# Flamingo block: columns of c and x loaded and scaled on GpSimd from the ninth head on

### Which function is being tuned?

```python
# x, ctx: (16, 256, 512) f32; 32 heads of 8 channels
x = x + tanh(g_xattn) * xattn(ctx, ctx, layernorm(x), ssm_kernel, D, 8)
x = x + tanh(g_ffn)   * ffn(layernorm(x), gate_up_packed, ..., down_scales)

def xattn(k, v, q, ssm_kernel, D, head_dim):      # k = v = ctx
    kv = einsum('bhil,bhjl->bijhl', k_, v_)       # 8 x 8 products of channels of one head
    y = irfft(rfft(kv, n=2*L) * rfft(ssm_kernel, n=2*L))[..., :L]   # causal convolution along L
    out = y + kv * D
    return einsum('bijhl,bhil->bjhl', out, q_)

def ffn(x, ...):                                  # 512 -> 2 x 1408 -> 512, 4-bit weights, scales per 128
    h = silu(x @ w_gate.T) * (x @ w_up.T)
    y = h @ w_down.T
    return y / sqrt(mean(y * y) + 1e-6)
```

### Which lines change?

For heads 0 to 7 nothing changes in what is computed where, apart from small shifts in the list. From head 8 on, `scale_rows`, `turn_c`, `take_c`, `make_q`, `turn_q` and `take_q` are gone. The host supplies c and x a second time, as columns already laid out with the repeat; SyncE loads them (`load_c_cols`, `load_q_cols`) as such. The three factors of each row (32 over c's power of two, the scale and the shift of x) are written to a small array in HBM (`store_factors`) and read back onto all partitions (`read_factors`); GpSimd multiplies the columns of c by one, and multiplies and shifts the columns of x by the two others. The rows of c and x are still loaded, for the peak and the moments, and for the sum with x.

```diff
+TURNED = 8
...
+TURNING = [(2, "scale_rows", 1), (6, "turn_c", 1), (7, "take_c", 1), (8, "pairs", 1, 0), (10, "pairs", 1, 1),
+           (11, "high", 1, 0), (11, "make_q", 1), (12, "low", 1, 0), (13, "high", 1, 1), (15, "turn_q", 1),
+           (15, "low", 1, 1), (16, "take_q", 1)]
+LOADING = [(0, "read_factors", 1), (2, "load_q_cols", 1), (5, "scale_c", 1), (7, "pairs", 1, 0), (9, "pairs", 1, 1),
+           (10, "high", 1, 0), (12, "high", 1, 1), (12, "low", 1, 0), (14, "low", 1, 1), (16, "scale_q", 1)]
+LOADING_AHEAD = [(14, "load_c_cols", 2), (20, "store_factors", 2)]
...
-           (18, "scalars", 2), (21, "turn_out", 0)]
+           (17, "conv", 0, 3, 3), (18, "weigh", 0, 3), (19, "sum", 0, 3), (19, "scalars", 2), (21, "turn_out", 0)]
...
+        factor_rows = nc.dram_tensor("factor_rows", [2, 3, P], F32, kind="Internal").ap()
...
+        col_factors = sb("col_factors", [P, 3, 2, EXT], F32)
...
             def load_c(head):
-                wait(sp, c_turned, head - 1)
+                if head < 2 + TURNED:
+                    wait(sp, c_turned, head - 1)
+                else:
+                    sp.wait_ge(c_peak, head - 1)
...
+            def load_c_cols(head):
+                sp.wait_ge(pairs_ready, 4 * head)
+                sp.dma_start(c_cols[:, :, :], ctx_columns[head]).then_inc(c_cols_loaded, 16)
+
+            def load_q_cols(head):
+                sp.wait_ge(z_filled, (head - 1) * LB * 3)
+                sp.dma_start(q_cols[:, head % 2], x_columns[head]).then_inc(q_cols_loaded[head % 2], 16)
+
+            def store_factors(head):
+                sp.wait_ge(q_affine, head + 1)
+                sp.wait_ge(c32_ready, head + 1)
+                sp.dma_start(factor_rows[head % 2].rearrange("k p -> p k"), small(head, C32, 3),
+                             allow_slow_non_contiguous=True).then_inc(factors_out, 16)
+
+            def read_factors(head):
+                sp.wait_ge(factors_out, 16 * (head - TURNED + 1))
+                sp.wait_ge(q_cols_ready, 2 * head)
+                first = factor_rows[head % 2:head % 2 + 1, 0, :]
+                everywhere = bass.AP(tensor=first.tensor, offset=first.offset, ap=[[0, P], [HALF, 6], [1, HALF]])
+                again = bass.AP(tensor=first.tensor, offset=first.offset, ap=[[0, P], [HALF, 6], [1, EXT - HALF]])
+                factors = col_factors[:, :, :, :].rearrange("p k h c -> p (k h) c")
+                sp.dma_start(factors[:, :, 0:HALF], everywhere).then_inc(factors_in, 16)
+                sp.dma_start(factors[:, :, HALF:EXT], again).then_inc(factors_in, 16)
...
+            def everywhere(kind):
+                a = [list(pair) for pair in col_factors[:, kind].ap]
+                return bass.AP(tensor=col_factors[:, kind].tensor, offset=col_factors[:, kind].offset,
+                               ap=[a[0], [0, LB], a[1], a[2]])
+
+            def scale_c(head):
+                pool.wait_ge(c_cols_loaded, 16 * (head - TURNED + 1))
+                pool.wait_ge(factors_in, 32 * (head - TURNED + 1))
+                cols = c_cols[:, :, :].rearrange("p (b h) c -> p b h c", h=2)
+                pool.tensor_tensor(cols, cols, everywhere(0), ALU.mult).then_inc(c_cols_ready, 2)
+
+            def scale_q(head):
+                pool.wait_ge(q_cols_loaded[head % 2], 16 * (head // 2 - (TURNED + 1 - head % 2) // 2 + 1))
+                cols = q_cols[:, head % 2].rearrange("p (b h) c -> p b h c", h=2)
+                pool.tensor_tensor(cols, cols, everywhere(1), ALU.mult).then_inc(q_scaled, 1)
+                pool.wait_ge(q_scaled, head - TURNED + 1)
+                pool.tensor_tensor(cols, cols, everywhere(2), ALU.add).then_inc(q_cols_ready, 2)
...
                 dve.reciprocal(small(head, CREC), small(head, CPOW)).then_inc(c_recip, 1)
+                dve.wait_ge(c_recip, n + 1)
+                dve.tensor_scalar(small(head, C32), small(head, CREC), 32.0, None, ALU.mult).then_inc(c32_ready, 1)
```

More of the change, by code:

```diff
@@ L99 @@
 WINDOWS.append(WINDOWS[-1] + HEAD_TICKS)
[L102 to L108, removed]
-          (18, "scalars", 2), (21, "turn_out", 0)]
+WINDOW = [(0, "add_attention", -1), (0, "load_taps", 1), (0, "conv", 0, 0, 0), (1, "load_c", 2),
+          (1, "weigh", 0, 0), (3, "load_x", 2), (3, "sum", 0, 0), (3, "norm_scalars", -1),
+          (4, "normalise", -1), (4, "conv", 0, 1, 0), (5, "conv", 0, 1, 1), (6, "weigh", 0, 1),
+          (7, "sum", 0, 1), (7, "turn_x", -1), (8, "x_high", -1), (8, "conv", 0, 2, 0),
+          (9, "conv", 0, 2, 1), (9, "x_low", -1), (10, "conv", 0, 2, 2), (11, "weigh", 0, 2), (12, "sum", 0, 2),
+          (14, "conv", 0, 3, 0), (15, "conv", 0, 3, 1), (15, "stats", 2), (16, "conv", 0, 3, 2),
+          (17, "conv", 0, 3, 3), (18, "weigh", 0, 3), (19, "sum", 0, 3), (19, "scalars", 2), (21, "turn_out", 0)]
@@ L110 @@
 for _n in range(2, HEADS + 1):
     _wide = WINDOWS[_n + 1] - WINDOWS[_n] if _n < HEADS else HEAD_TICKS
-    for _at, _stage, _shift, *_rest in WINDOW:
+    _stages = (WINDOW + (TURNING if _n + 1 < TURNED else LOADING)
+               + (LOADING_AHEAD if _n + 2 >= TURNED else []))
+    for _at, _stage, _shift, *_rest in sorted(_stages, key=lambda stage: stage[0]):
         _own = _n + _shift
@@ L169, in wait, with flamingo_block @@
         eng.wait_ge(sem, count)
-def flamingo_block(nc, x, ctx, g_xattn, g_ffn, taps, skip, gu_packed, gu_scales, dn_packed, dn_scales,
+def flamingo_block(nc, x, ctx, x_columns, ctx_columns, g_xattn, g_ffn, taps, skip, gu_packed, gu_scales, dn_packed, dn_scales,
                    identity, out):
@@ L204, in flamingo_block @@
         bn = sb("bn", [P, 2, 6], F32)
-        head_small = sb("head_small", [P, 4, 17], F32)
+        head_small = sb("head_small", [P, 4, 18], F32)
+        col_factors = sb("col_factors", [P, 3, 2, EXT], F32)
         tap_factor = sb("tap_factor", [P, HEADS], F32)
@@ L258, in h_at @@
             return (odd_high, odd_low)[part][:, c, rows]
-        PEAK, CPOW, CREC, MEAN, VAR, VE, RS, QS, QB, RF, MEAN2, VAR2, VE2, RS2, QB2, NEG, NEG2 = range(17)
+        PEAK, CPOW, CREC, MEAN, VAR, VE, RS, C32, QS, QB, RF, MEAN2, VAR2, VE2, RS2, QB2, NEG, NEG2 = range(18)
         (MINUS_HALF, TANH_X, TANH_F, MAX_W, MAX_D, PEAK_W, PEAK_D, POW_W, POW_D, REC_W, REC_D, NORM_W, NORM_D,
@@ L298, in flamingo_block @@
         stored = [sem(f"stored{n}") for n in range(X1_SLOTS)]
+        c_cols_loaded, factors_out, factors_in, c32_ready, q_scaled = (
+            sem("c_cols_loaded"), sem("factors_out"), sem("factors_in"), sem("c32_ready"), sem("q_scaled"))
+        q_cols_loaded = [sem(f"q_cols_loaded{n}") for n in range(2)]
         z_zeroed = sem("z_zeroed")
@@ L420, in _ @@
                         load_taps(*what)
+                    elif stage == "load_c_cols":
+                        load_c_cols(*what)
+                    elif stage == "load_q_cols":
+                        load_q_cols(*what)
+                    elif stage == "store_factors":
+                        store_factors(*what)
+                    elif stage == "read_factors":
+                        read_factors(*what)
                     elif stage == "finish":
@@ L441, in turn_c @@
             def turn_c(head):
-                wait(pe, c_cols_ready, turned["c"] * 2)
+                wait(pe, c_cols_ready, head * 2)
                 wait(pe, x1_ready, turned["out"])
@@ L448, in turn_q @@
             def turn_q(head):
-                wait(pe, q_cols_ready, turned["q"] * 2)
+                wait(pe, q_cols_ready, head * 2)
                 wait(pe, xn_lo, turned["x"])
@@ L456, in turn_out @@
                 wait(pe, c_cols_ready, turned["c"] * 2)
-                wait(pe, x1_ready, turned["out"])
+                wait(pe, x1_ready, head)
                 pe.wait_ge(o_ready, (head + 1) * LB)
@@ L474, in turn_x @@
                 wait(pe, q_cols_ready, turned["q"] * 2)
-                wait(pe, xn_lo, turned["x"])
+                wait(pe, xn_lo, head)
                 pe.wait_ge(xn_rows_ready, head + 1)
@@ L608, in _, with scale_rows @@
         def _(act):
-            def scale_c(head):
+            def scale_rows(head):
                 act.wait_ge(c_recip, head + 1)
@@ L701, in _ @@
             act.dma_start(packed_gu[:, 0:head_words], gu_packed[:, 0:head_words]).then_inc(gu_loaded[0], 16)
-            scale_c(0)
+            scale_rows(0)
             take_c(0)
@@ L705, in _ @@
             take_q(0)
-            scale_c(1)
+            scale_rows(1)
             pairs_high(0, 0)
@@ L722, in _ @@
             take_sums(0, 3)
-            scale_c(2)
+            scale_rows(2)
             make_q(2)
@@ L747, in _ @@
                         take_sums(*what)
-                    elif stage == "scale_c":
-                        scale_c(*what)
+                    elif stage == "scale_rows":
+                        scale_rows(*what)
+                    elif stage == "take_c":
+                        take_c(*what)
                     elif stage == "make_q":
                         make_q(*what)
```

(12 more changed lines are left out.)

### What did one profiled run look like?

One profiled execution on the slowest core, in us unless ns is written; L12 is line 12 of the kernel. 1 busy time (PEld: TensorE's weight loads), 2 busy tenths in 40 slices (PEclk: granted clock), 3 DMA queues, 4 the chain that ended last, 5 costly groups with the idle time before them and its releaser, 6 DMA issues.

```text
span 991.1 us, 14981 instructions
## 1 busy us (share of the span) xinstructions
PE 891.5 (90%) x5362; PEld 533.9 (54%) x5362; DVE 618.7 (62%) x1225; ACT 670.3 (68%) x1196; POOL 513.1 (52%) x584
## 2 busy tenths in 40 slices
PE   3967886799899899999999999999999999999997
PEld 1846664566555455555555555555555555543343
DVE  7883578877856766667666666666666666621110
ACT  3234566767877877787777777777777777677840
POOL 6443455566655655566656554555566665222221
PEclk9987999999999999999999999999999999999999
DMA  5104111111111111111111011111111100000001
GB/s 169 34 11 87 34 32 33 32 33 43 43 34 43 43 33 43 44 43 44 43 38 29 31 40 36 44 43 44 43 43 43 44 22 12 12 11 11 22 11 43
DMA packets 25978, 38.22 MB, mean 39 GB/s; under 512 B 3312, under 2 KB 13168, under 8 KB 25776
## 3 DMA queue, kind: packets, MB, share of 16 engines
q1 hardware_dynamic: 24896, 35.06, 12.7%
q10 hardware_dynamic: 1008, 2.20, 0.7%
HBM read 28.76 MB, written 8.49 MB: 38 GB/s over the span
## 4 chain that ended last, share of the span: by engine, by line
PE 72%; DVE 11%; ACT 9%; issue 4%; POOL 2%; DMA 1%; SPq 1%; ACTq 0%; DVEq 0%; POOLq 0%
PE conv L492 19%; PE gate_up L513 12%; PE gate_up L515 12%; PE y_sum L542 6%; PE y_sum L543 6%; PE y_sum L541 6%; ACT pair_hi L640 3%; PE turn_a L438 3%; PE turn_b L438 2%; PE y_sum L469 2%; ACT gate_up L672 2%; DVE o_cols L929 2%; DVE z L910 2%; ACT q_rows L617 2%; DVE z L913 1%
## 5 line engine op out<-in xcount | busy, mean ns | idle before, releaser
L672 ACT ACTIVATE gate_up<-gate_up,step_scale 128x512 f32<-128x512 f32 (+1 forms) x594 | 356.2, 615 | 169.9 <-PE gate_up L515 168.0
L513 PE MATMUL gate_up<-xn_cols,w_gu 128*128 128x512 f16 (+1 forms) x792 | 280.2, 357 | 35.8 <-ACT gate_up L672 22.4
L515 PE MATMUL gate_up<-xn_cols,w_gu 128*128 128x512 f16 (+1 forms) x792 | 279.1, 356 | 0.0
L492 PE MATMUL conv<-pair_hi,t_in 128*128 128x288 f16 x1232 | 252.7, 288 | 12.2 <-DVE z L918 8.6
L777 POOL TENSOR_TENSOR pair<-c_cols 128x1024 f32<-128x1024 f32 x64 | 144.0, 2250 | 108.5 <-ACT c_cols L624 108.3
L929 DVE TENSOR_REDUCE o_cols<-z 128x128 f32<-128x1280 f32 x112 | 166.3, 1484 | 4.8
L492 PEld LDWEIGHTS conv<-pair_hi,t_in 128*128 128x128 f16 x1232 | 119.9, 98 | 83.0 <-DVE z L918 17.6
L962 DVE SCALAR_TENSOR_TENSOR silu_g<-gate_up,step_scale,silu_g 128x512 f32<-128x512 f32 (+1 forms) x99 | 68.1, 688 | 153.7 <-PE gate_up L515 153.6
L785 POOL TENSOR_TENSOR pair_lo<-pair,pair_hi 128x1152 f16<-128x1152 f32 x64 | 152.0, 2389 | 0.6 <-ACT pair_hi L640 0.6
L910 DVE TENSOR_TENSOR z<-conv,q_cols 128x512 f32<-128x512 f32 x124 | 85.3, 688 | 95.9 <-PE conv L492 95.6
L513 PEld LDWEIGHTS gate_up<-xn_cols,w_gu 128*128 128x128 f16 x792 | 77.3, 98 | 122.3 <-ACT gate_up L672 56.8
(11 more groups left out here) (141 smaller groups left out, 1229.6 us busy)
## 6 DMA issues: line engine op xcount, KB each, us to landing
c_in<-ctx SPq DMA_DIRECT2D x64, 128.0 KB
t_in<-toeplitz_taps SPq DMA_DIRECT2D x32, 256.0 KB, 3.1
out<-x SPq DMA_DIRECT2D x64, 128.0 KB
x_in<-x SPq DMA_DIRECT2D x62, 128.0 KB
h_odd<-dn_rows SPq DMA_DIRECT2D x4, 320.0 KB, 7.6
packed_gu<-gu_packed ACTq DMA_DIRECT2D x1, 1152.0 KB, 7.5
h_even<-dn_packed ACTq DMA_DIRECT2D x1, 384.0 KB, 8.1
x_in<-x ACTq DMA_DIRECT2D x2, 128.0 KB
```

The costliest lines, as they stand in the source:

```text
L492: mm = pe.matmul(conv_home(head, n)[:, half, 0:PAIRS], w, m[:, head % 2, 2 * b + half, :], start=(b == 0 and part == 0 and m is pair_hi), ...
L513: pe.matmul(bank, w, xn_cols[:, g % 2, 0, k, columns(g)], start=(k == 0), stop=False, skip_group_check=(k > 0))
L515: mm = pe.matmul(bank, w, xn_cols[:, g % 2, 1, k, columns(g)], start=False, stop=True, skip_group_check=(k > 0))
L672: act.activation(bank, bank, ACT.Copy, scale=step_scale[:, k, up * IC + u:up * IC + u + 1]).then_inc(step_scaled, 1)
```

### How long did it take before?

| | before |
|---|---|
| median of three runs | 989.03 us |
| profiled execution, its own time | 992.93 us |
| its span in the profile | 991.1 us |
| TensorE matmul busy | 891.5 us (90%) |
| ScalarE busy | 670.3 us (68%) |
| VectorE busy | 618.7 us (62%) |
| GpSimd busy | 513.1 us (52%) |
| TensorE in the chain that ended last | 72% |
| DMA packets | 25978, of them under 512 B 3312 |
| HBM read, written | 28.76 MB, 8.49 MB |

### Did it help?

| | before | after |
|---|---|---|
| median | 988.81 us (4 runs) | 1201.45 us (4 runs, 1199.98 to 1205.13) |
| profiled execution, its own time | 992.93 us | 1205.13 us |
| its span | 991.1 us | 1203.3 us |
| DMA packets, of them under 512 B | 25978, 3312 | 80120, 51312 |

What follows compares the result with a forecast made beforehand. TensorE was taken to bound the kernel before; after, a loop of 28.7 us, 2.0 above the head's 26.7, adds 46 us over 23 heads, less some 8: 989 + 38 = 1027 us, range 957 to 1072.

Steps and rivals of the forecast that it cites:

- the side: Whole kernel's time: predicted slower by over 1% at chance 0.54, faster by over 1% at 0.36, within 1% at 0.10.
- TensorE bounds the kernel before, and two turns per head cost 34 us.: On TensorE, busy 96 of 100 us: two turns removed per head, some 0.7 us each, 34 us over 24 heads.
- that relief off the path: On ScalarE: it loses four stages per head, which the prediction held to be off the path.
- Three passes on GpSimd of 1.7 us each.: On GpSimd: three added passes over 768 elements, about 1.7 us each, 5.2 us per head.
- A loop of GpSimd's work and the trip, with 19.6 us of work.: From head to head on GpSimd: 19.6 us work plus about 9 us trip, loop 28.7 us against the head's 26.7.
- The read takes 6 to 7 us with its issue.: Factors read back onto all partitions: 1536 small packets, taken as 6 to 7 us with the issue.
- The store is 384 single elements; 256 small packets landed in 2.2 us, I take 2.5.: Store of a head's factors to memory: taken as 2.5 us, part of a trip of about 9 us.
- Less some 8 us that the stages' lead over their use absorbs once.: From the loop's 46 us over 23 heads, some 8 us taken off once for the stages' lead over their use.
- The range, up to 1072 us: Whole kernel's time: predicted 1027 us, range 957 to 1072.

### Why the prediction got the side right and the size wrong

The main cause of the measured 212 us is a loop of one head to the next: GpSimd's work of a head, then the trip of the next head's three factors to memory and back, which can only start once that work is done. It takes 34.7 us in the trace (19.9 of work, 14.8 of trip) where a head took 26.7 us. With the trip alone left out (factors set once) the kernel took 954.4 us instead of 1201.5: everything else that the change brings fits under TensorE. That run also says how the trip's whole cost, 247 us, divides: 10.3 us per head more (35.3 against 25.0) over 23 heads make 238 us, the first head's scaling starts 15 us later (225.9 against 210.7), and some 3 us come back after the last one. What made the trip so long was the store of the factors as 384 single elements: 158 us hang on it (below).

- **TensorE bounds the kernel before, and two turns per head cost 34 us.** Nearly right. With the trip left out the gain was 37 us (991.6 us for the kernel before on that chip, 954.4). Not all of it is the turns' own time: TensorE's busy time fell by 23 us (891.5 to 868.3), and the rest is waits that went, most of them for ScalarE, which lost four stages per head (15.1 us of matmuls' waits for it from 300 to 780 us before, 6.5 without the trip). The prediction had put that relief off the path; no run parts the two.
- **Three passes on GpSimd of 1.7 us each.** Nearly right: 1.8 us, 5.4 us per head. The Trainium skill, page "GPSIMD Engine Reference", section "3.1 Elementwise — side-by-side cycle accounting", puts the addition of two fp32 tensors at 4497 ns for 2048 elements. By proportion, an estimate from that figure, it is 2249 ns at 1024 elements and 1686 ns at 768; the trace has 2232 ns and 1807 ns, the second 7% above.
- **A loop of GpSimd's work and the trip, with 19.6 us of work.** Right, mechanism and size: 19.9 us.
- **The read takes 6 to 7 us with its issue.** Right in the turn shown, 6.4 and 0.4 us; its median over 24 was 6.7 us, so 7.1 us with the issue.
- **"The store is 384 single elements; 256 small packets landed in 2.2 us, I take 2.5."** This is the step that failed. The store took 7.8 us in that turn of the loop, median 8.6, up to 10.4. The row it was taken from was of packets of 88 bytes (22 KB in 256). A row nearer in kind was overlooked (below the list). The trip was 14.8 us and not 9, the loop 34.7 us and not 28.7. With the same 1.5 KB stored in 128 pieces of 12 bytes, and nothing else changed, the store landed in 2.8 us, a head took 28.8 us and the kernel 1043.9 us (one run): with the store that I had assumed, the loop that I had summed. Of the 212 us, 158 hang on that one store. With the load of the taps, the convolution's matrix, moved out from behind the store the kernel still took 1182.5 us (one run) and the store 7.9 us, with no packet of another load or store of that queue under way while it was, so it is the store's own doing.
- **"Less some 8 us that the stages' lead over their use absorbs once."** Wrong in sign: a head took 8.6 us more (35.3 against 26.7), which over 23 heads is 198 of the 212 us, and 14 more came on top. Even with the quick store 55 us were lost (1043.9 against 988.8), where 23 heads of 2.1 us more make 48. A late pair is not needed by TensorE for a while, but ScalarE stands at the split of the pairs in order, and the rescaling that TensorE's next gate_up matmul waits for stands behind it. So delay passes on: TensorE waited 7.9 us in one piece at 609.8 us. And the first trip adds 15 us at the start.
- **The range, up to 1072 us**, allowed the trip 2 us more than the middle, for a term that rested on one row of another shape. 23 heads multiply each us of that term, and the store alone was 6 us over.

The row that was nearer in kind stands in the same view of the kernel before, a store to memory in 32 pieces of 4 bytes:

```profile
tap_scale<-k_small SPq DMA_DIRECT2D x1, 0.1 KB, 3.2
```

With a twelfth of the pieces of the factors' store it took 1.0 us longer than the 256 pieces of 88 bytes (2.2 us). From 3.2 us at 32 pieces and 8.6 at 384 it looks as if the time grows with the number of such pieces; that was not tested.

The Trainium skill, page "DMA: Bandwidth & Descriptors", section "Rules for kernel authors", says that an access whose last dimension is strided becomes one descriptor per element, and advises to make it contiguous. The trace agrees: the kernel with 12-byte pieces has 73976 packets against 80120, that is 6144 less, 256 for each of 24 stores. The same page of the Trainium skill, section "Anatomy of one DMA — SWDGE (gpsimd) path", written for DMAs that GpSimd issues, warns that a DMA's completion can come surprisingly long after its write when that goes to HBM, and puts a DMA's fixed cost near 2.0 us. This store is issued by SyncE. The late completion is in the trace: in the kernel with the taps moved away all packets of one store had been moved 1.3 us after its issue, and it landed after 8.2 us. As to the size, the store in 12-byte pieces, 2.8 us, is near the 2.0 us, the one in single elements, 8.6 us, is not, and there the measurement decides.

The rival explanation, that three times as many packets, 5.4 us more GpSimd work per head and a lower TensorE clock made the kernel slow whatever the order, fell. With the same work and DMAs in another order (statistics, scalars and store of the factors 6 to 9 ticks earlier, two buffers of factors) the kernel took 998.1 us, 0.67% above before. What kept it from the gain was again the store: a shorter loop of 26.2 us, in which the next head's scalars still stand behind the scaling of c and the pairs, and VectorE waiting 53 us for the stores of results behind it. With that order and the store in 12-byte pieces it took 965.5 us, 2.8% faster than before. So the idea of the change pays once the trip is off the loop, up to 37 us. The kernels that show it scale by wrong factors: what a right one needs, a quick store whose read can still spread the factors over all partitions, was not built. The last 11 us between 965.5 and 954.4 us were not looked into either: 0.3 us per head and a start 4.5 us later are what the rows show.

### What carries over to other kernels?

When a value goes to memory and back, write down the loop from one use to the next: all work that stands, in program order, between the arrival of one and the departure of the next, plus store, read and issue; if that is longer than the period of the bounding engine, the kernel runs at the loop's pace and every busy share looks harmless. Put the departure as early as its inputs allow, ahead of what waits for the last arrival. Price a store by a row with pieces of the same size going to the same memory (here 32 pieces of 4 bytes had taken 3.2 us), and where there is none of the same number, give that term a wide range before it is multiplied by the number of rounds.

### What did the runs show of the hardware?

A store of 1.5 KB to HBM took 8.6 us in 384 pieces of 4 bytes and 2.8 us in 128 pieces of 12 bytes (medians; 2.1 us in the kernel with two buffers). The number of pieces alone does not explain it: 256 pieces of 88 bytes landed in 2.0 to 2.3 us in the kernels of this case, 32 pieces of 4 bytes in 3.2 us; no run varies one with the other fixed. The pieces of the slow store are not moved slowly, they land late. In the kernel with the taps moved away the packets' records show all 24 stores alone on their queue; in 22 of them the last packet ended 1.2 us after the issue (2.1 and 2.2 us in the others), and they landed after 7.4 to 9.8 us.

What is issued behind such a store lands late too: a load of 256 KB for the convolution, issued 0.4 us behind the store, took 8.0 us with the small pieces, 3.5 us without, and 3.1 us in the kernel before. In the turn of the changed kernel that begins at 610 us, the store and the load were issued at 630.2 and 630.6 us; all packets of both had been moved by 633.6 us, and both landed at about 638 us. This is so where the load stands right behind the store; in the kernels with two buffers it stands behind the read of the factors, and took 5.8 us with 384 pieces and 6.3 us with 128.

In the kernel with two buffers the packets of the main DMA queue took 34.2% of the 16 engines' span with 384 pieces (992.7 us) and 23.6% with 128 (964.5 us), for the same bytes. In the changed kernel's own order the shares hardly differ, 22.6% of 1203.3 us and 22.5% of 1042.1 us; there the store has few transfers beside it.

TensorE did not come back at full pace from its wait of 7.9 us in the kernel after (start us, us, engine line op, shapes, idle before):

```profile
617.64 0.61 PE L562 MATMUL gate_up<-xn_cols,w_gu 128*128 128x512 f16 x1 [7.88 <-ACT gate_up L721]
618.05 0.63 PE L564 MATMUL gate_up<-xn_cols,w_gu 128*128 128x512 f16 x1
...
621.32 0.38 PE L562 MATMUL gate_up<-xn_cols,w_gu 128*128 128x512 f16 x1
621.53 0.38 PE L564 MATMUL gate_up<-xn_cols,w_gu 128*128 128x512 f16 x1
```

The granted clock was 1.00 from 600 to 609 us, before the wait, 0.74 in the mean while TensorE stood idle, 0.50 (1.2 GHz) from 617.6 to 619.9 us and 1.00 (2.4 GHz) from 620.5 us on. The distance from one matmul of 512 columns to the next is 0.41 us in the first of these and 0.21 us in the second. Over a longer stretch, from 500 to 600 us, the granted clock was 0.88 in the kernel after and 1.00 before. It is a consequence of the waits and not their cause: with the trip left out it was 1.00 again in that stretch.
